# A fused Mamba, FFN, attention and FFN kernel: another order of the fill, one more bank for the second Mamba and for the scan's input, another form of softplus

**Trace summary.** How to read it: one execution, slowest core, us unless ns; L and a number is a source line. 1 busy time by engine, 2 the same in 40 slices (tenths; PEclk the granted TensorE clock), 3 DMA queues, 4 the chain that set the end, 5 groups by cost and what they waited for, 6 DMA issues and landing times.

```text
span 700.5 us, 12753 instructions
## 1 busy us (share of the span) xinstructions
PE 602.0 (86%) x4394; PEld 555.6 (79%) x4394; DVE 529.3 (76%) x1159; ACT 379.0 (54%) x790; POOL 400.0 (57%) x339
## 2 busy tenths in 40 slices
PE   2347789239999999989998999999999999999998
PEld 1113279229998899989997999899999999999998
DVE  4568778966788978987898689987989797545454
ACT  4738546624747674666655574757475641514131
POOL 1265469976767596759766686778575566000000
PEclk9975669757999999999998999999999999999999
DMA  3861302211103011221122212121121000000000
GB/s 96 327 188 62 120 8 74 113 60 64 58 27 121 20 64 65 68 76 66 63 72 69 73 63 73 61 80 63 49 85 53 28 13 2 20 1 12 1 20 8
DMA packets 18162, 45.29 MB, mean 65 GB/s; under 512 B 2799, under 2 KB 13488, under 8 KB 13746
## 3 DMA queue, kind: packets, MB, share of 16 engines
q1 hardware_dynamic: 18098, 44.48, 18.3%
HBM read 40.01 MB, written 1.31 MB: 59 GB/s over the span
## 4 chain that ended last, share of the span: by engine, by line
PE 40%; POOL 15%; issue 9%; DVE 7%; ACT 1%; POOLq 0%; DVEq 0%; ACTq 0%
PE ps L1100 11%; PE ps L961 7%; POOL yacc L435 7%; PE ps L962 7%; PE ps L963 7%; POOL st L422 6%; PE ps L1150 2%; DVE X L926 1%; DVE st L825 1%; PE ps L1163 1%; PE ps L1020 1%; POOL yacc L442 1%; PE ps L1141 1%; POOL sp_e L414 1%; DVE sp_ln L785 1%
## 5 line engine op out<-in xcount | busy, mean ns | idle before, releaser
L422 POOL TENSOR_TENSOR st<-st,rows_ring 128x512 f32<-128x512 f32 x128 | 167.4, 1308 | 108.5 <-DVE st L825 108.5
L1100 PE MATMUL ps<-down,inner_ring 128*128 128x128 f32 (+1 forms) x1408 | 171.2, 274 | 0.0
L1100 PEld LDWEIGHTS ps<-down,inner_ring 128*128 128x128 f32 (+1 forms) x1408 | 165.2, 191 | 0.7
L912 DVE TENSOR_TENSOR inner_ring<-sg,ps 128x512 f32<-128x512 f32 x176 | 118.9, 679 | 59.2 <-ACT sg L639 33.1
L639 ACT ACTIVATE sg<-ps 128x512 f32<-128x512 f32 x176 | 104.8, 597 | 105.7 <-PE ps L963 102.7
L825 DVE TENSOR_TENSOR_SCAN st<-dA,ps 128x512 f32<-128x512 f32 x128 | 155.5, 1215 | 2.7
L435 POOL TENSOR_TENSOR yacc<-yacc,st 128x512 f32<-128x512 f32 x112 | 143.4, 1280 | 7.7
L961 PE MATMUL ps<-xhi,gate_hi 128*128 128x256 f32 x352 | 104.1, 296 | 17.4 <-DVE xlo L862 17.4
L594 ACT ACTIVATE dA<-delta,A 128x255 f32<-128x255 f32 x256 | 105.3, 495 | 15.6 <-DVE delta L792 15.4
L961 PE MATMUL ps<-xhi,up_hi 128*128 128x256 f32 x352 | 106.2, 302 | 0.4 <-DVE inner_ring L912 0.3
L962 PE MATMUL ps<-xlo,gate_hi 128*128 128x256 f32 x352 | 102.2, 290 | 0.0
(11 more groups left out here) (144 smaller groups left out, 824.9 us busy)
## 6 DMA issues: line engine op xcount, KB each, us to landing
rows_ring<-bc SPq DMA_DIRECT2D x32, 1024.0 KB, 4.8
moved_rows<-inner_ring SPq DMA_DIRECT2D x96, 32.0 KB, 1.8
inner_ring<-gate_w SPq DMA_DIRECT2D x1, 1408.0 KB, 9.7
inner_ring<-up_w SPq DMA_DIRECT2D x1, 1408.0 KB, 12.7
down<-down_w SPq DMA_DIRECT2D x2, 512.0 KB, 14.2
out<-X SPq DMA_DIRECT2D x8, 128.0 KB, 1.8
X<-x SPq DMA_DIRECT2D x1, 896.0 KB, 5.8
down<-down_w SPq DMA_DIRECT2D x1, 384.0 KB, 8.4
```

The costliest lines, as they stand in the source:

```text
L422: nc.gpsimd.tensor_tensor(st[:, i % NST], st[:, i % NST], row, ALU.mult).then_inc(s["m_p"], 1)
L912: nc.vector.tensor_tensor(inner[:, j], sg[:, k % 2], two(bank_of(q, 2 * j + 1)), ALU.mult).then_inc(s["f_in"], 1)
L1100: ins = nc.tensor.matmul(bank_of(q, 2 * NP + e)[:, c * H:(c + 1) * H], act_in, down[0:rows, e, n, :], start=n == 0, stop=n == NB - 1)
```

**Old kernel.**

- median of three runs: 702.1 us (695.49 to 703.54)
- profiled execution, its span: 702.15 us, 700.5 us
- busy PE, PEld, DVE, ACT, POOL: 602.0, 555.6, 529.3, 379.0, 400.0 us
- scans (DVE): 128, mean 1215 ns, 155.5 us
- dbx products (DVE): 128, mean 693 ns, 88.7 us
- C products and sums (POOL): 128 of 1308 ns, 112 of 1280 ns
- chain that ended last: PE 40%, POOL 15%, issue 9%, DVE 7%
- VectorE's first scan state starts at, last sum of sequence 0 is gated at: 27.39 us, 82.25 us
- first matmul of the first FFN, of the second FFN of the queue: 94.49 us, 158.75 us

**Task.**

```python
x = x + mamba(layernorm(x))      # 256 inner channels, 16 states, convolution over 4 taps
x = x + ffn(layernorm(x))        # 8 experts, top 2, inner width 352
x = x + attention(layernorm(x))  # gated, relu(q k)^2
x = x + ffn(layernorm(x))

# mamba
hidden, gate = split(rmsnorm(x) * norm_scale @ in_w + in_b)
h = silu(sum(conv_w[k] * xp[:, k:k + T] for k in range(4)) + conv_b)
ts, B, C = split(h @ xproj_w)
delta = softplus(ts @ dt_w + dt_b)
state = exp(A * delta) * state + delta * B * h     # over the time steps
y = (sum(state * C) + D * h) * silu(gate)
out = y @ out_w + out_b

# ffn: all experts are computed, then weighted
out = sum(w[e] * (up(x, e) * silu(gate(x, e)) @ down[e]) for e in range(8))
```

**Patch.** The gate and up weights are loaded at the start and only the down weights later. The gate and up splits are cut into halves and have planned places of their own, the gate's before the first scan, the up's behind it. The second Mamba's products (u = 1) use rot[2] instead of the bank that all share, and the first Mamba's gate projection uses rot[3]; the first FFN's later products therefore wait for these banks' readers. The scan input of sequence 0 alternates between two banks. The softplus is formed as max(x, 0) - (u - 1 - e) + ln(u), with the bracket worked out beside the logarithm and the last sum on GpSimd (VectorE for sequence 0). The three taps of the convolution become six planned steps. The skip product (D * h) of sequence 0 is added last instead of first. The bias products use operands of 128 rows, and one matmul over the whole width instead of one for each half. The stages of each Mamba can be shifted singly (SHIFT, for sequences 0, 1 and 2), and the numbers of the plan are new.

```diff
 NSUM = 1
-ROWS = 33
...
+TAPS = {"split_in": 7.58}
+WEIGHTS = {"split_gate0": 17.75, "split_gate1": 20.25, "lo_gate0": 21.72, "lo_gate1": 24.46, "split_up0": 37.96,
+           "split_up1": 67.95, "split_uv": 73.85, "load_down": 81.49, "lo_up0": 142.89, "lo_up1": 146.41,
+           "lo_uv": 149.51}
+SHIFT = {"m_stats": [0, -68.2, -1.1], "m_pow": [-15.9, -64.4, -0.2], "m_nb": [-0.5, -65.8, 0],
+         "m_norm": [-11.5, -57.6, -0.7], "m_turn": [1.1, -57.9, 0.5], "m_hi": [-1.5, -48.4, 0],
+         "m_lo": [-3.9, -47.7, -0.0], "m_ph": [-1.5, -49.0, 0.7], "m_pad": [-0.7, -38.14, 0],
+         "m_tap0": [0.9, -39.1, 0.3], "m_mul1": [0, -8.7, -0.7], "m_add1": [-4.4, -3.82, -1.1],
+         "m_mul2": [-21.7, -2.77, -1.2], "m_add2": [-1.2, 1.05, 0], "m_mul3": [-3.1, 5.16, 0],
+         "m_add3": [14.7, 8.8, 0], "m_h": [1.4, 7.1, 1.1], "m_xp": [-0.7, 10.85, 4.6], "m_xe": [-5.8, 4.3, -1.0],
+         "bc_out": [-9.5, -0.2, 0], "m_dt": [3.4, 8.25, 0.2], "m_abs": [0.3, -4.46, -10.3], "m_e": [0.1, -3.93, 0.4],
+         "m_u": [0, -4.11, 0.7], "m_ln": [2.2, -4.2, 3.8], "m_v": [-5.6, 6.12, 2.5], "m_pos": [-0.1, 5.6, 0.5],
+         "m_delta": [-1.2, 9.62, 0], "m_gate": [0, 0, 0], "m_out": [-0.1, -22.2, 0], "m_res": [-0.6, 0, 0],
+         "m_dx": [0.7, 2.9, 2.6], "m_y0": [42.9, -3.2, -2.5], "m_pg": [-65.8, -0.8, 4.8], "m_g": [35.9, 0.1, -1.4]}
+STATE = {"dbx": -2.07, "scan": -0.06, "mulC": 1.51, "sum": 4.91}
 
 
...
     def put(at, table, arg, stretch=1.0):
         for name, lag in table.items():
-            plan.append((at + lag * stretch, name, arg))
+            own = SHIFT.get(name, ())
+            extra = own[arg] if isinstance(arg, int) and arg < len(own) else 0
+            plan.append((at + lag * stretch + extra, name, arg))
 
...
-    put(AT["weights"], WEIGHTS, 0)
+    put(AT["in"] + moved("in", 0), WEIGHTS, 0)
     return [(name, arg) for _, name, arg in sorted(plan, key=lambda entry: entry[0])]
...
         ones_rows = sb("ones_rows", [ROWS, P], F32R)
-        rowb = sb("rowb", [ROWS, 4 * P], F32R)
...
+
+        def mamba(u):
+
+            return rot[2] if u == 1 else mambaps
+
+        def states_in(u, n):
+
+            return two(rot[1]) if u == 0 and n % 2 else dbxps
...
-            def load_experts(_):
                 sp.dma_start(gate_raw, gate_w).then_inc(s["d_gate"], 16)
                 sp.dma_start(up_raw, up_w).then_inc(s["d_up"], 16)
                 for sem, dst, src in (("d_rw", rw_raw[:], router_w), ("d_uv", uv_raw, uv_w), ("d_wo", wo[:], wo_w)):
                     sp.dma_start(dst, src).then_inc(s[sem], 16)
+
+            def load_down(_):
                 for k in range(NB):
                     rows = min(P, FI - k * P)
...
+            def conv_product(k):
+
+                def product(u):
                     if u == 0:
                         return
-                    done = (2 * PAD - 1) * (u - 1) + 2 * (k - 1)
+                    if k == 1:
+                        pool.wait_ge(s["m_pad"], u + 1)
+                    if u > 1 or k > 1:
+                        pool.wait_ge(s["m_sum"], PAD * (u - 1) + k - 1)
+                    w = v(V_CW, IT * KC).rearrange("p (a k) -> p a k", a=IT)[:, :, k:k + 1].broadcast_to([P, IT, T])
+                    nc.gpsimd.tensor_tensor(tap[:], xpad[:, :, k:k + T], w, ALU.mult).then_inc(s["m_tap"], 1)
+                return product
+
+            def conv_sum(k):
+
+                def tap_sum(u):
+                    if u == 0:
+                        return
+                    pool.wait_ge(s["m_tap"], PAD * (u - 1) + k)
                     if k == 1:
                         pool.wait_ge(s["m_tap0"], u + 1)
-                        pool.wait_ge(s["m_pad"], u + 1)
-                        if u > 1:
-                            pool.wait_ge(s["m_conv"], u)
-                    else:
-                        pool.wait_ge(s["m_tap"], done)
-                    w = v(V_CW, IT * KC).rearrange("p (a k) -> p a k", a=IT)[:, :, k:k + 1].broadcast_to([P, IT, T])
-                    nc.gpsimd.tensor_tensor(tap[:], xpad[:, :, k:k + T], w, ALU.mult).then_inc(s["m_tap"], 1)
-                    pool.wait_ge(s["m_tap"], done + 1)
-                    nc.gpsimd.tensor_tensor(conv[:], conv[:], tap[:],
-                                            ALU.add).then_inc(s["m_tap" if k < PAD else "m_conv"], 1)
-                return tap_step
-
-            def m_w2(u):
-                pool.wait_ge(s["m_w"], u + 1)
-                nc.gpsimd.tensor_tensor(sp_e[:], sp_e[:], sp_ln[:], ALU.subtract).then_inc(s["m_w2"], 1)
+                    nc.gpsimd.tensor_tensor(conv[:], conv[:], tap[:], ALU.add).then_inc(s["m_sum"], 1)
...
+                return tap_sum
+
+            def m_delta(u):
+                if u == 0:
+                    return
+                pool.wait_ge(s["m_pos"], u + 1)
+                pool.wait_ge(s["m_ln"], u + 1)
+                pool.wait_ge(s["m_dA"], u * NS)
+                pool.wait_ge(s["m_dx"], u)
+                nc.gpsimd.tensor_tensor(delta[:], sp_e[:], sp_ln[:], ALU.add).then_inc(s["m_delta"], 1)
 
...
+            def split_gate(k):
+
+                def part(_):
+                    act.wait_ge(s["d_gate"], 16)
+                    half = slice(k * HALF, (k + 1) * HALF)
+                    nc.scalar.copy(gate_hi[:, half], gate_raw[:, half]).then_inc(s["w_gh"], 1)
+                return part
+
...
+                    ins = nc.scalar.activation(gact[:, it], two(mambaps if u else rot[3])[:, it], ACT.Silu, bias=v(V_INB + IT + it))
                 ins.then_inc(s["m_g"], 1)
...
+            def split_gate(k):
+
+                def part(_):
+                    dve.wait_ge(s["w_gh"], k + 1)
+                    half = slice(k * HALF, (k + 1) * HALF)
+                    nc.vector.tensor_tensor(gate_lo[:, half], gate_raw[:, half], gate_hi[:, half].bitcast(F32),
+                                            ALU.subtract).then_inc(s["w_gl"], 1)
+                return part
+
...
-
-            def m_w(u):
-                dve.wait_ge(s["m_ln"], u + 1)
-                nc.vector.scalar_tensor_tensor(out=sp_ln[:], in0=sp_u[:], scalar=-1.0, in1=sp_ln[:], op0=ALU.add,
-                                               op1=ALU.subtract).then_inc(s["m_w"], 1)
+                ins.then_inc(s["m_conv0"], 1)
+
+            def m_v(u):
+
+                dve.wait_ge(s["m_u"], u + 1)
+                nc.vector.scalar_tensor_tensor(out=sp_e[:], in0=sp_u[:], scalar=-1.0, in1=sp_e[:], op0=ALU.add,
+                                               op1=ALU.subtract).then_inc(s["m_v"], 1)
+
+            def m_pos(u):
+                dve.wait_ge(s["m_v"], u + 1)
+                nc.vector.scalar_tensor_tensor(out=sp_e[:], in0=two(mamba(u)), scalar=0.0, in1=sp_e[:], op0=ALU.max,
+                                               op1=ALU.subtract).then_inc(s["m_pos"], 1)
 
             def m_delta(u):
-                dve.wait_ge(s["m_w2"], u + 1)
                 if u:
-                    dve.wait_ge(s["m_dA"], u * NS)
-                nc.vector.scalar_tensor_tensor(out=delta[:], in0=two(mambaps), scalar=0.0, in1=sp_e[:], op0=ALU.max,
-                                               op1=ALU.add).then_inc(s["m_delta"], 1)
+                    return
+                dve.wait_ge(s["m_pos"], 1)
+                dve.wait_ge(s["m_ln"], 1)
+                nc.vector.tensor_tensor(delta[:], sp_e[:], sp_ln[:], ALU.add).then_inc(s["m_delta"], 1)
...
-                if i:
+                if u:
                     dve.wait_ge(s["m_scan"], i)
+                elif n > 1:
+                    dve.wait_ge(s["m_scan"], n - 1)
                 row = rowsbc[:, g % NCH, n % CH, 0:1, :].broadcast_to([P, IT, T])
-                nc.vector.tensor_tensor(dbxps, dxps, row, ALU.mult).then_inc(s["m_dbx"], 1)
+                nc.vector.tensor_tensor(states_in(u, n), dxps, row, ALU.mult).then_inc(s["m_dbx"], 1)
 
...
+            def bank_name(u):
+                return "second" if u == 1 else "mamba"
+
...
-                project(u, IT, "m_pg")
+                if u == 0:
+                    pe.wait_ge(s["m_lo"], 1)
+                    project(u, rot[3], IT, "m_pg")
+                    return
+                free("mamba")
+                pe.wait_ge(s["m_lo"], u + 1)
+                project(u, mambaps, IT, "m_pg")
                 reader["mamba"] = ("m_g", u + 1)
 
             def m_xp(u):
                 if u == 0:
...
-                reader["mamba"] = ("m_delta", u + 1)
+                reader[bank_name(u)] = ("m_pos", u + 1)
...
                 pe.wait_ge(s["m_yg"], u + 1)
+                nc.tensor.matmul(mambaps[:, 0:T], ones_rows[:], ob_rows, start=True, stop=False)
                 for c in range(NC):
                     bank = mambaps[:, c * H:(c + 1) * H]
-                    nc.tensor.matmul(bank, ones_rows[:], ob_rows, start=True, stop=False)
                     for it in range(IT):
```

(73 more changed lines are left out.)

128 lines of the change are left out of this document (65 added, 63 removed).

**Outcome.** The edit saved 3.5% of the run time.

The changed kernel takes 675.3 us (median of four runs, 673.82 to 676.44), the kernel before 699.75 (four runs, 695.49 to 703.54): a ratio of 0.965, 95% interval 0.958 to 0.972. The profiled execution of the changed kernel spans 672.2 us. The kernel before has two groups of times: in the three later comparisons 13 runs took 695.5 to 699.4 us, at a mean granted TensorE clock of 0.938 to 0.946 of full speed, and 14 took 701.7 to 705.5, at 0.927 to 0.937. Its profile (702.15 us) is of the second group, so differences read from it come out some us larger than those of the medians.

A forecast was written before the change was run, and what follows sets the result against it. The prediction took the Mamba scans to bound the kernel until about 170 us and TensorE after that. Gains of 12 (splits and early stages), 2 (softplus), 3 (input banks) and 1 (bias products) gave 702 - 18 = 684 us, range 672 to 696.

The forecast's parts named there:

- the form of the bias products: Over the whole kernel: bias products in one instruction instead of two gain about 1 us.
- The fill: Everything up to the second FFN: apart from a few bias products, the only place to gain; counted at 17 us.
- the weight splits and the second Mamba's early steps: First scan: moving these out of VectorE's way gains 12 us of the 14 counted there.
- a second input bank: First scan: two input banks may remove the 0.2 us hand-over of each state, 16 times: 3 us.
- a shorter softplus: Sequence 0: softplus loses a GpSimd step of 1.26 us and a VectorE step of 0.69: 2 us.
- The wait for the second scan: TensorE's wait of 21.5 us stays, since that scan runs beside the first FFN.
- the 4 us of up_lo and uv_lo: Second scan: takes over 3 us of up_lo and 1 us of uv_lo; nothing more given back for it.
- the new order there: Later stages: their reordered plan may cost or give some microseconds; nothing in the sum.
- its strongest way to the other side: Second scan and FFN stall each other, 3 us in seven periods; down weights cost 5 us: 710 us.
- down weights that would hold up the first scan: First scan: down weights, issued between row loads, might delay it by 5 us.
- a gain above 2%: Whole kernel: faster by over 2%, given chance 0.67; within 2% 0.29, slower 0.04.

**Why the prediction came out right, and which steps of it missed.**

**The main cause of the measured gain is the form of the bias products**, which the prediction put at 1 us. With only these products changed, the kernel before took 681.7 us instead of 699.05; with only them taken back, the changed kernel took 696.0 instead of 675.3. They are worth 17 to 21 us of the 24.4; set against the group of runs of the kernel before with the higher granted clock (695.5 to 699.4 us) they are worth some 16. Before, each bias was two products of 33 rows among products of 128; now it is one of 128 rows. The starts of TensorE's matmuls show it: attention's output block took 1.70 us and now takes 1.09, that of v 1.63 and 0.95, the Mamba's 1.66 and 1.08. One merged product of 33 rows keeps only about half of this gain (686.2 us), so the rows count and not only the number of products. The prediction's step that failed is this term of its sum: it counted an instruction saved, and not what a product of another height costs its neighbours. The rows to see it were in the profile before: a product of 33 rows and 128 columns had the next start 0.25 us behind it, while a product of 128 rows and 256 columns, twice the width, has it 0.12 us behind. Timeline of TensorE before:

```profile
176.17 0.28 PE L961 MATMUL ps<-xhi,gate_hi 128*128 128x256 f32 x1
176.29 0.28 PE L962 MATMUL ps<-xlo,gate_hi 128*128 128x256 f32 x1
...
225.79 0.32 PE L1018 MATMUL ps<-rowb,ones_rows 33*128 33x128 f32 x1
226.04 0.71 PE L1020 MATMUL ps<-outw,yacc 128*128 128x128 f32 x4
```

**The fill gained about what was said, but its terms came out otherwise.** The fill is everything up to the second FFN. The prediction counted 17 us for it: 12 for the weight splits and the second Mamba's early steps, which held VectorE up in the first scan, 3 for a second input bank and 2 for a shorter softplus. The first scan fell from 51.3 to 31.4 us, the first FFN began 19.2 us sooner and the second 21.7; against the kernel before with the new bias products the second began 19.9 us sooner. In the scan itself more went than was counted, 19.8 us for 15. With the splits alone put back into it, it took 12.0 us longer, of which 6.6 were left at the first FFN, and the kernel took 7.2 us more (682.5). So the splits are worth less on the whole than VectorE's rows say, since they stand elsewhere now. One of these places has a price that the prediction put at nothing: ahead of the scan VectorE waits anyway, but ScalarE does not, and its halves of gate_hi (2.63 us) delay the activation behind the convolution from 14.89 to 17.18 us. The first state starts 1.3 us later than before (28.7 us instead of 27.4); with the splits put back it starts at 26.3. So the softplus's 2 us do not show at the start of the scan: with the splits out of its way about 1 of them does. The second input bank was put at 3 us; with one bank a state took 2.14 us again instead of 1.90, and the kernel 3.1 us more (678.4). What the second Mamba's own bank and the order bring was not taken apart.

**The wait for the second scan stayed**, as said: 22.4 us, before 21.5. That scan did not get longer by the 4 us of up_lo and uv_lo which the prediction charged to it. It took 50.7 us instead of 55.8. Half of up_lo was done while VectorE waited for the sum of the first scan's states anyway, the other half ahead of the second scan's first state (66.43 to 68.04 us, the state at 69.32); only the remainders of the router and of uv, 1.0 us, lie inside it. Why the second scan got shorter was not tried.

**The later stages gave back about 12 us**, for which the prediction's sum had nothing. It said that the new order there may cost or give some microseconds, and held a loss as its strongest way to the other side, 3 us in each of seven periods, together with down weights that would hold up the first scan, which they did not: VectorE's only waits in it were 0.9 us for TensorE's sums. Against the kernel before with the new bias products, the changed one needed 504.1 us instead of 491.9 from the second FFN to the last, with the same matmuls. The trace says in what form: 3.3 us more of waiting, and about 34 us at half of TensorE's clock instead of 14, which costs 10 us. In the records the clock falls after TensorE has waited: for example after waits of 1.4 and 2.4 us ahead of an FFN (its norm and its input's low part stood behind softplus steps and a scan on VectorE), where products then came 0.21 us apart instead of 0.12 for over 5 us. The Trainium skill names two levels, 1.2 and 2.4 GHz (TensorE: Matmul & The Clock Gate, section What's actually happening); the 0.21 and 0.12 us, a ratio of 1.75, lie near that. What in the plan causes it stays open, and part of it may be no cause in the plan at all: the kernel before, with the old plan, spent 23 us at half of the clock over the same stretch, where the same plan with the new bias products spent 14. These 9 us, worth over 4, come without any change of the plan, and some 4 of the 12 may be of that kind. Moving the softplus steps out of that place shortened the one stretch by 2.9 us and made the kernel 3.3 us slower, since TensorE now waited 9.1 us instead of 0.7 for another product of VectorE; the old planned times for all later stages made it 9.1 us slower (684.4), and those for the FFN side alone left it where it was (673.7). The loss is largest in the four FFNs behind the fill (149.7 us instead of 141.6), so it may be how the shorter fill and the steady part meet; that was not shown.

So the forecast of 684 us was 9 us too high, and it lay in its range with some luck, since misses of opposite sign partly cancel: 16 us too little for the bias products and 3 for the fill, nothing for the 12 us that the later stages lose, and a start from 702.1 us where the kernel before later came out at 699.75 (684 - 16 - 3 + 12 - 2 = 675). The call of a gain above 2% was helped in the same way: with the bias products alone put back the kernel took 696.0 us, within 1% of the kernel before. The direction and the gain of the fill were foreseen; that they show in the total is the work of a term that the prediction put at 1 us.

**What to carry to other kernels.**

Look for matmuls of odd height among full ones on a busy TensorE, and read their price from the starts of their neighbours, not from their own durations: filling a bias operand with zeros up to 128 rows and taking the whole width at once was worth 2.5% here. Undo a small part of a large change alone before telling where the gain came from; all the rest of the change, with the trace's most visible difference, the fill, was worth 6 us net, and the least visible part 16 or more. When a plan moves steps of an in-order engine, look at what stands ahead of the next operand of every other engine: the splits that cost VectorE nothing ahead of the scan cost 2.3 us on ScalarE, and a wait of TensorE of 3.8 us was followed by over 5 us at half of its clock. Compare two profiles' time at half clock before calling a difference of a few microseconds a cause.

**What the runs showed of the hardware.**

- A product of 33 rows and 128 columns costs TensorE 0.25 us to the next start and about 0.1 us more at the step into it and at the step out of it, though its weight load takes 183 ns against 191 for 128 rows. Products of 96 rows among those of 128 show no such cost (two of them in 0.22 us, as two of 128). What in the engine makes the difference was not tried.
- After a wait of 22 us for the second scan, TensorE's clock came back after 11.5 us in one kernel, and after 17.5 and 17.6 in two others, of which one has the same plan as the first. The rows don't tell what decides it.
- The same wait of 1.3 us for the same operand was followed by half of the clock in one kernel (275.4 to 278.7 us) and not in another with the same plan. So short waits of TensorE are a risk to its clock and not a fixed price. The kernel before took 695.5 to 699.4 us in runs with a mean granted clock of 0.938 or more and 701.7 to 705.5 in those with 0.937 or less.
